# Host-laid-out inputs, routing beside the last attention group, and keys spread batch by batch

## The edit

The host hands over x, the context (as it is and transposed), the weights (already transposed and stacked) and the constants in the layouts of SBUF, and puts the output back in order. All setup transpositions go, with their copies; a bias row becomes a product with a whole constant tile. The splits of the first experts' weights move to GpSimd, beside A. Values are stored head by head, so that a transfer between SBUF buffers moves runs of 512 bytes instead of 32. Seeds and weights of later stages are loaded piece by piece beside B. The first group's routing is interleaved with the last attention group. GpSimd makes the spread keys in C, one product per batch, two batches ahead, into two buffers; the split of the last experts' weights moves from C to B.

```diff
         xl = sb("xl", [P, 2 * GT], F32R)
         xf = sb("xf", [P, GT], F32, place["xl"])
-        KS = sb("KS", [P, NB * HK], F32R)
-
-        wraw = sb("wraw", [P, 4, P], F32, place["KS"])
-        w13raw = sb("w13raw", [P, 17 * P], F32, place["KS"] + 16 * P)
-        w2raw = sb("w2raw", [P, NB * 64 + 128], F32, place["KS"] + 16 * P + 4 * 17 * P)
-        VS = sb("VS", [P, NB, NC * VW])
+        KS = sb("KS", [P, 2, HK], F32R)
+        QS = sb("QS", [P, NHG * GT], F32R)
+        VX = sb("VX", [P, 2 * NC * P + 704])
+
+        VS = sb("VS", [P, NC, 3, NB, HD])
         WBH = sb("WBH", [P, 17 * P], F32R)
         WBL = sb("WBL", [P, 17 * P], F32R)
-        UPH = sb("UPH", [P, 8 * 2 * P], F32R, place["WBH"])
-        UPL = sb("UPL", [P, 8 * 2 * P], F32R, place["WBL"])
+        UPH = sb("UPH", [P, 8 * 2 * P], F32R)
+        UPL = sb("UPL", [P, 8 * 2 * P], F32R)
         W2T = sb("W2T", [P, 9, P])
         sg = sb("sg", [P, 2, GT])
...
-        Vn = sb("Vn", [P, NB, P])
-        bctx = sb("bctx", [1, NB * S])
-        ct = sb("ct", [P, P], F32, place["bctx"])
+        Vn = sb("Vn", [P, NH, NB, HD])
+        ct = sb("ct", [P, P])
         CR = sb("CR", [P, RING, GT], F32, place["CN"])
...
+        CB = sb("CB", [P, 4 * P + 28])
+        I, B0 = CB[:, 0:P], CB[:, P:2 * P]
+        bvr, tgbo = CB[:, 2 * P:3 * P], CB[:, 3 * P:4 * P]
+        gbr, cols = CB[:, 4 * P:4 * P + 16], CB[:, 4 * P + 16:4 * P + 20]
+        tg, mask4 = CB[:, 4 * P + 20:4 * P + 24], CB[:, 4 * P + 24:4 * P + 28]
         xn = sb("xn", [P, GT])
-        WX = sb("WX", [P, 3, P])
+        W4 = sb("W4", [P, 4, P])
+        WX = W4[:, 1:4, :]
...
         def _(sp):
-            def load_x(g, signal):
-                sp.dma_start(X[:, g * GT:(g + 1) * GT].rearrange("p (b d) -> p b d", b=GB),
-                             x[g * GB:(g + 1) * GB].rearrange("b t d -> t b d")).then_inc(signal, 16)
-
-            sp.dma_start(I[:], ident).then_inc(in_id, 16)
-            sp.dma_start(CN[0:S, :, :], ctx.rearrange("b s d -> s b d")).then_inc(in_ctx, 16)
-            load_x(0, in_x0)
-            raw = w13raw[:, 0:16 * P].rearrange("p (u j d) -> p u j d", u=2, j=8)
-            for e in range(2):
-                for u in range(2):
-                    src = w13[e::2, 64 * u:64 * u + 64, :].rearrange("j i d -> i j d")
-                    sp.dma_start(raw[64 * e:64 * e + 64, u], src).then_inc(in_w13, 16)
-
-            sp.dma_start(w13raw[0:64, 16 * P:17 * P], w13_s[64:P, :]).then_inc(in_w13, 16)
-            sp.dma_start(w13raw[64:P, 16 * P:17 * P], w13_s[0:64, :]).then_inc(in_w13, 16)
-            load_x(1, in_x)
-            sp.dma_start(w2raw[:, 0:NB * 64].rearrange("p (e i) -> p e i", e=16),
-                         w2.rearrange("e d i -> d e i")).then_inc(in_w2, 16)
-            for n in range(2):
-                sp.dma_start(w2raw[:, NB * 64 + 64 * n:NB * 64 + 64 * n + 64], w2_s).then_inc(in_w2, 16)
-            sp.dma_start(cols[:, 1:2], bq.unsqueeze(1)).then_inc(in_col, 16)
-            sp.dma_start(cols[:, 2:3], bk.unsqueeze(1)).then_inc(in_col, 16)
-            load_x(2, in_x)
-            load_x(3, in_x)
-            sp.wait_ge(vs_zero, 1)
-
+            def load_x(g):
+                sp.dma_start(X[:, g * GT:(g + 1) * GT], x[:, g * GT:(g + 1) * GT]).then_inc(in_x[g], 16)
+
+            load_x(0)
+            for g in range(NG):
+                sp.dma_start(cT[:, g * GS:(g + 1) * GS], ctxT[:, g * GS:(g + 1) * GS]).then_inc(in_ct[g], 16)
+            for g in range(1, NG):
+                load_x(g)
+            sp.dma_start(w13raw[:], w13).then_inc(in_w13, 16)
+            sp.dma_start(W2T[:], w2).then_inc(in_w2, 16)
             sp.wait_ge(vs_zero, 1)
             sp.wait_ge(v_done, NG)
             for h, c, row, key, n in pieces:
-                col = c * VW + (h % UH - chunk_head(c)) * HD
-                sp.dma_start(VS[row:row + n, :, col:col + HD],
-                             Vn[key:key + n, :, h * HD:(h + 1) * HD]).then_inc(in_vs, 16)
+                sp.dma_start(VS[row:row + n, c, h % UH - chunk_head(c)], Vn[key:key + n, h]).then_inc(in_vs, 16)
+
+            def later_load(n):
+
+                if n < 4:
+                    at = n % 2 * (NC * P // 2)
+                    half = slice(at, at + NC * P // 2)
+                    sp.dma_start(VX[:, n // 2 * NC * P:(n // 2 + 1) * NC * P][:, half],
+                                 vs_seed[:, half]).then_inc(in_seed, 16)
+                elif n < 8:
+                    sp.dma_start(upraw[:, (n - 4) * GT:(n - 3) * GT], up[:, (n - 4) * GT:(n - 3) * GT]).then_inc(in_up, 16)
+                elif n < 10:
+                    sp.dma_start(downw[:, 4 * (n - 8):4 * (n - 7), :], down[:, 4 * (n - 8):4 * (n - 7), :]).then_inc(
+                        in_up, 16)
 
             def weight_rows(m, g):
...
                                      at[m.per * k + e:m.per * k + e + 1, :].to_broadcast([n, GT])).then_inc(
                                          ring_in[k % RING], 16)
+                    if m is mB and m.units * g + k >= RING:
+                        later_load(m.units * g + k - RING)
 
             sp.wait_ge(a_pv, START + NG)
             for g in range(NG):
                 weight_rows(mB, g)
-            sp.wait_ge(ks_done, NG * NHG * HG)
-            for n in range(2):
-                sp.dma_start(VX[:, n * NC * P:(n + 1) * NC * P], vs_seed).then_inc(in_seed, 16)
             sp.wait_ge(mB.h_done, START + NG * mB.units)
-            sp.dma_start(upraw[:].rearrange("p (e n) -> p e n", e=8),
-                         up.rearrange("e k n -> k e n")).then_inc(in_up, 16)
-            sp.dma_start(downw[:], down.rearrange("e k n -> k e n")).then_inc(in_up, 16)
-            sp.wait_ge(up_split, 2 * NG)
             for g in range(NG):
                 weight_rows(mD, g)
             for g in range(NG):
                 sp.wait_ge(x_done, START + mD.x_base + g + 1)
-                sp.dma_start(out[g * GB:(g + 1) * GB].rearrange("b t d -> t b d"),
-                             X[:, g * GT:(g + 1) * GT].rearrange("p (b d) -> p b d", b=GB)).then_inc(stored, 16)
+                sp.dma_start(out[:, g * GT:(g + 1) * GT], X[:, g * GT:(g + 1) * GT]).then_inc(stored, 16)
             sp.wait_ge(stored, 16 * NG)
 
...
             nc.gpsimd.memset(RK[:].bitcast(F32), 0.0)
-            nc.gpsimd.memset(RQ[:].bitcast(F32), 0.0)
-            nc.gpsimd.memset(ones[:], 1.0).then_inc(built, 1)
-            pool.dma_start(graw[0:16, :], gate_w).then_inc(in_gw, 16)
-            pool.dma_start(graw[16:24, :], router_w).then_inc(in_gw, 16)
-            pool.dma_start(cols[:, 0:1], b0.unsqueeze(1)).then_inc(in_b0, 16)
-
-            for dst, src in ((tg[:, 0:2], g_xattn), (tg[:, 2:4], g_ffn)):
-                pool.dma_start(dst, src.partition_broadcast(P)).then_inc(in_small, 16)
+            nc.gpsimd.memset(RQ[:].bitcast(F32), 0.0).then_inc(built, 1)
+            nc.gpsimd.memset(VS[:], 0.0).then_inc(vs_zero, 1)
 
             def inv_std(n):
                 pool.wait_ge(var_rdy, n)
                 nc.gpsimd.tensor_tensor(rstd[:], ve[:], mhalf[:], ALU.pow).then_inc(rstd_rdy, 1)
 
-            def spread_keys(g, split_terms):
-
-                for s in split_terms:
-                    keys = kr[:, s, bass.ds(g * GS, GS)].rearrange("p (b k) -> p b k", b=GB)
-                    dst = KS[:, bass.ds(g * (GB * HK), GB * HK)].rearrange(
-                        "p (b s h k) -> p b s h k", b=GB, s=NHG, h=HG)[:, :, s]
-                    for h in range(HG):
-                        nc.gpsimd.tensor_tensor(dst[:, :, h], keys,
-                                                mask4[:, h:h + 1].unsqueeze(2).to_broadcast([P, GB, S]),
-                                                ALU.mult).then_inc(ks_done, 1)
+            def expand_keys(n, par, first=False):
+
+                if not first:
+                    pool.wait_ge(c_sc, NHG * (n - 1))
+                keys = kr[:, :, bass.ds(n * S, S)].unsqueeze(2).to_broadcast([P, NHG, HG, S])
+                heads = mask4.unsqueeze(1).unsqueeze(3).to_broadcast([P, NHG, HG, S])
+                nc.gpsimd.tensor_tensor(KS[:, par, :].rearrange("p (s h k) -> p s h k", s=NHG, h=HG), keys, heads,
+                                        ALU.mult).then_inc(ks_done, 1)
+
+            def split_w13(n):
+
+                part = slice(n * GT, min(17 * P, (n + 1) * GT))
+                nc.gpsimd.tensor_copy(WBH[:, part], w13raw[:, part]).then_inc(w_split, 1)
+                wait_apart(pool, w_split, 2 * n + 1)
+                nc.gpsimd.tensor_tensor(WBL[:, part], w13raw[:, part], WBH[:, part].bitcast(F32),
+                                        ALU.subtract).then_inc(w_split, 1)
 
             pool.wait_ge(built, 1)
             inv_std(1)
-            for dst, src in ((bvr[:], bv), (tgbo[:], bo), (gbr[:], gate_b)):
-                pool.dma_start(dst, src.partition_broadcast(P)).then_inc(in_small, 16)
-            nc.gpsimd.memset(VS[:], 0.0).then_inc(vs_zero, 1)
```

(198 more changed lines are left out.)

193 lines of the change are left out of this document (55 added, 138 removed).

## The program it belongs to

```python
# x: 16 x 128 x 128; ctx: 16 x 77 x 128; g: two pairs of gates
x = x + tanh(g_xattn[0]) * attention0(layernorm(x), ctx)   # one head, keys = values = ctx
x = x + tanh(g_ffn[0])   * experts16(layernorm(x))         # sigmoid, top 4 of 16, plus a shared one
x = x + tanh(g_xattn[1]) * attention1(layernorm(x), ctx)   # 16 heads of 8, with Wq, Wk, Wv, Wo
x = x + tanh(g_ffn[1])   * experts8(layernorm(x))          # softmax, top 2 of 8

def attention0(query, info):
    q = einsum('bsq,hq->bsh', query, W) + b
    return softmax(q @ info.T) @ info

def experts16(x):
    scores = sigmoid(x @ gate_w.T)
    idx = top_k(scores + gate_b, 4)
    w = 2.5 * scores[idx] / sum(scores[idx])
    return sum(w_e * (swiglu(x @ w13_e.T) @ w2_e.T)) + swiglu(x @ w13_s.T) @ w2_s.T

def attention1(x, ctx):
    q, k, v = x @ Wq.T + bq, ctx @ Wk.T + bk, ctx @ Wv.T + bv
    return heads(softmax(q @ k.T / sqrt(8)) @ v) @ Wo.T + bo
```

## Baseline

| | us |
|---|---|
| median of 3 runs (lowest, highest) | 352.36 (352.06, 352.9) |
| profiled execution, its own time | 349.74 |
| its span | 347.9 |
| PE busy | 303.9 (87%) |
| DVE busy | 264.4 (76%) |
| ACT busy | 170.2 (49%) |
| POOL busy | 108.1 (31%) |
| X<-in_x, median from issue to landing | 4.8 |
| POOL products of the key spread, 64 | 47.1 |

### One profiled run, no edit

How to read it: one execution, slowest core, us unless ns; L and a number is a source line. 1 busy time by engine, 2 the same in 40 slices (tenths; PEclk the granted TensorE clock), 3 DMA queues, 4 the chain that set the end, 5 groups by cost and what they waited for, 6 DMA issues and landing times.

```text
span 347.9 us, 5912 instructions
## 1 busy us (share of the span) xinstructions
PE 303.9 (87%) x1543; PEld 225.6 (65%) x1543; DVE 264.4 (76%) x738; ACT 170.2 (49%) x441; POOL 108.1 (31%) x186
## 2 busy tenths in 40 slices
PE   1898997599998989976898888888987999999995
PEld 1476875366664756744776877877875667676662
DVE  0777697899789998675478778769786877968562
ACT  2343675142423324338588788788882323332421
POOL 5601488703406951052223524424401010100000
PEclk9998798999999999998999999999999999999999
DMA  7931342340523304526000000000003315162461
GB/s 169 200 83 11 24 26 17 95 151 5 183 60 98 117 32 131 170 96 183 0 3 0 1 2 1 0 0 3 1 3 122 122 43 171 32 191 53 151 183 30
DMA packets 44335, 25.78 MB, mean 74 GB/s; under 512 B 25085, under 2 KB 35829, under 8 KB 44309
## 3 DMA queue, kind: packets, MB, share of 16 engines
q1 hardware_dynamic: 43333, 25.00, 27.2%
q10 hardware_dynamic: 720, 0.33, 0.5%
q0 software_dynamic: 256, 0.15, 0.3%
HBM read 23.59 MB, written 1.25 MB: 71 GB/s over the span
## 4 chain that ended last, share of the span: by engine, by line
PE 48%; DVE 21%; SPq 12%; ACT 7%; issue 7%; DMA 3%; DVEq 1%; ACTq 0%
PE bank L593 18%; PE Ybank L615 11%; SPq L297 7%; PE bank L761 4%; DVE sg L1289 4%; DVE hb L1296 3%; ACT PX L1025 2%; DVE cmx L1384 2%; DVE recT L1400 2%; DVE st L1125 2%; SPq L286 1%; PE bank L734 1%; PE Tb L509 1%; DVE xn L1139 1%; PE bank L745 1%
## 5 line engine op out<-in xcount | busy, mean ns | idle before, releaser
L935 ACT ACTIVATE sg<-bank 128x512 f32<-128x512 f32 x64 | 38.1, 597 | 75.5 <-PE bank L593 55.5
L356 POOL TENSOR_TENSOR rstd<-ve,mhalf 128x4 f32<-128x4 f32 x16 | 16.2, 1014 | 129.7 <-DVE ve L1132 129.7
L1296 DVE TENSOR_TENSOR hb<-sg,CR 128x512 f32<-128x512 f32 x64 | 46.6, 728 | 12.6 <-issue 4.9
L365 POOL TENSOR_TENSOR KS<-kr,mask 128x308 fp32r<-128x308 f32 (+1 forms) x64 | 47.1, 771 | 3.0 <-ACT kr L924 3.0
L1289 DVE TENSOR_TENSOR sg<-sg,bank 128x512 f32<-128x512 f32 x64 | 43.5, 680 | 4.5 <-ACT sg L935 2.4
L1384 DVE TENSOR_REDUCE cmx<-bank 128x4 f32<-128x308 f32 x64 | 28.3, 472 | 17.3 <-PE bank L734 17.0
L593 PE MATMUL bank<-xh,WBH 128*128 128x512 f32 x68 | 34.5, 508 | 5.7 <-DVE sg L1289 4.9
L593 PE MATMUL bank<-xh,UPH 128*128 128x512 f32 x64 | 36.2, 565 | 0.0
L615 PE MATMUL Ybank<-hb,W2T 128*128 128x512 f32 x64 | 33.1, 598 | 3.3 <-DVE hb L1296 3.3
L615 PE MATMUL Ybank<-hb,downw 128*128 128x512 f32 x64 | 33.0, 599 | 0.1
L1025 ACT ACTIVATE PX<-bank,cmx 128x77 f32<-128x77 f32 x128 | 29.3, 354 | 0.0
(11 more groups left out here) (210 smaller groups left out, 642.5 us busy)
## 6 DMA issues: line engine op xcount, KB each, us to landing
CR<-comb_rows SPq DMA_DIRECT2D x64, 128.0 KB, 3.0
CR<-comb_rows SPq DMA_DIRECT2D x32, 256.0 KB, 3.3
VX<-in_vs_seed SPq DMA_DIRECT2D x2, 640.0 KB, 5.0
X<-in_x SPq DMA_DIRECT2D x4, 256.0 KB, 4.8
w13raw<-in_L_ffn_w SPq DMA_DIRECT2D x4, 256.0 KB, 8.4
upraw<-in_L_ffn_up_proj SPq DMA_DIRECT2D x1, 1024.0 KB, 5.4
out_x<-X SPq DMA_DIRECT2D x4, 256.0 KB, 3.7
CN<-in_ctx SPq DMA_DIRECT2D x1, 616.0 KB
```

The source lines that it names most:

```text
L365: nc.gpsimd.tensor_tensor(dst[:, :, h], keys, mask4[:, h:h + 1].unsqueeze(2).to_broadcast([P, GB, S]), ALU.mult).then_inc(ks_done, 1)
L935: A(sg[:, k % 2, :], Gb[k % 2][:], ACT.Silu).then_inc(m.s_done, 1)
L1296: V.tensor_tensor(hb[:, k % 2, :], sg[:, k % 2, :], CR[:, k % RING, :], ALU.mult).then_inc(m.h_done, 1)
```

## On the chip

Run time went down by 4.0%.

The changed kernel takes 338.39 us (median of 4, 337.07 to 339.97); the kernel before took 352.63 us (median of 4, 352.06 to 352.98). The ratio is 0.960, 95% interval 0.955 to 0.965: 14.2 us faster. The forecast of 336 us was 2.4 us too low, inside its range of 329 to 343.

What follows compares the result with a forecast made beforehand. The prediction took three stretches to matter: setup, hand-over from attention to first experts, and stage three with new GpSimd work. 352.4 - 14 - 3 + 2 gave about 337 us, put at 336 for shorter later loads; range 329 to 343.

Steps and rivals of the forecast that it cites:

- Setup: Before the first attention scores: their matmuls start at about 13 us instead of 27.41, minus 14 us.
- Attention and hand-over: From first attention scores to the first experts' landed weight rows: minus 2 us, and minus 1 more including the first expert group.
- routing first and long value copies: From router's sum to landed weight rows: 11.5 us instead of 13.5 with VectorE routing first and 512-byte value runs, minus 2.
- 26.9 us from scores to router's sum unchanged: Attention, from first scores to the router's sum at 54.30 us: body hardly changed, so no gain counted.
- less interference: First expert group, counted together with the wider output store: minus 1 us.
- a lower clock in attention: From first scores to router's sum: clock may fall since TensorE has less to do before; no size given.
- Stage three: GpSimd's 16 key products, some 2.8 us a batch, fit its buffers but share something with VectorE: plus 2 us.
- The way to slower: Stage three: GpSimd overruns each batch and VectorE's work doubles, adding over 20 us, about 358 us; chance of slower 0.02.
- The last 1 us: Loads further in: a shorter setup may also shorten them, so 336 us instead of about 337.

## Afterwards

### Why the time was forecast about right, though two of its parts were not

**The main cause.** The kernel got 14.2 us faster because the change takes two things off the way to the first experts. TensorE no longer transposes context and weights ahead of the first attention scores, and GpSimd no longer spreads keys beside attention. With the transpositions, their copies and the bias row put back into the changed kernel, the first scores start at 25.98 instead of 15.28 us and the kernel takes 344.7 instead of 337.3 us. With 24 of the old spreads added on top, the first store of the experts' weight rows comes 3.3 us later again, and the kernel takes 351.6 us, close to the 352.4 of the kernel before. The difference of the last two steps is 6.8 us by the medians, 4.5 by the ratios to the kernel before (0.995 and 0.982), and about 4 between executions at like mean clocks (347.6 to 348.9 against 343.7 and 343.9 us). So the transpositions are about half of the gain and the spreads 3 to 7 us of it; that the sum comes out at the kernel before is in part the lower clock of most executions with the spreads, and up to 4 us stay without a cause.

**Setup, forecast at minus 14.** The reason was right: with inputs laid out, one load, the statistics, one power and one transposition are left. The size was not: 11.4 us in the first trace, 12.1 in a second. The step that failed was to count only data that the scores need. The copy of the normalised rows ends near 12.3 us, and the scores start at 16.05 instead of the 13 that were forecast. TensorE works in order, and its program puts the score weights of two later groups and the first values ahead of them, 11.64 to 15.4 us. Which part of the setup mattered was shown by the kernel before with all the new loads and its transpositions kept: scores at 25.59 instead of 27.41 us, and 351.0 us, a gain of 1.4. There the first normalisation fell from 5.32 to 1.12 us, since GpSimd no longer issues loads and clears a buffer beside it, and TensorE's list of transpositions, with the PSUM copies between them, set the time all the same.

**Attention and hand-over, forecast at minus 2 for routing first and long value copies, with 26.9 us from scores to router's sum unchanged, and minus 1 for less interference.** From scores to the first row store the kernel before took 34.1 us and the changed one 31.1, but to the landing of the first rows the gain was 1.7 us (2.2 in the second trace), and to the first weighting of the experts 0.6 (0.3). So neither the terms nor, where it counts, the sum fits: VectorE's first normalisation of stage B (the first experts), stretched by the first two key products on GpSimd, ends after the rows have landed. Routing in its old order on all three engines gave a store at 47.20 us against 47.17, and 337.7 us: it is worth nothing. Value copies in runs of 512 bytes alone, in the kernel before, gave 351.1 against 352.4 us (ratio 0.993 to 1.001) and no earlier store. ScalarE did stand for these copies until 59.0 us, as the forecast read, but GpSimd's spreads and the normalisation behind them ended about as late. What shortened the way to the store was interference, which the forecast had placed in the first expert group, as a part of 1 us, and not in attention and the router. The 26.9 us from scores to sum, forecast as unchanged, were 26.0 and went back to 27.2 with the spreads added; the 7.2 us from sum to store were 5.1 and went back to 7.0. A spread on GpSimd holds VectorE's short operations between SBUF buffers: with spreads added, a copy of 16 columns took 0.68 instead of 0.17 us, and an addition of 64 columns 0.66 instead of 0.22, each on the way from the router's sum to its weights. The forecast also feared a lower clock in attention, since TensorE has less to do before it. From 20 to 40 us the granted clock was 1.00 in the changed kernel and 0.83 before; it fell to 1.2 GHz only during the first group's routing, from 43 us on, as TensorE stood (0.02 us busy between 43 and 44).

The Trainium skill, "SBUF — State Buffer", section "Who interferes with whom", says that a VectorE copy, cast or tensor_scalar in a 2-port mode, or a VectorE instruction with two SBUF inputs beside a GpSimd one that reads SBUF, is blocked for the other engine's whole instruction when that one was issued first. This case agrees: the added spreads read SBUF and take 0.71 to 0.74 us each, and the copy and the addition came out about half a microsecond longer. Not every such instruction did: a subtraction of 308 columns with two SBUF inputs, between the two, took 0.47 us against 0.46. By the same section of the Trainium skill a reduction never contends on this chip; the traces agree, as a reduction of 308 columns out of SBUF took 0.46 us beside the spreads and without them.

**Stage three, forecast at plus 2.** It was 0 to 0.7 us by the two traces of the changed kernel (101.99 us before; 102.73 and 101.95), and leaving the key products out moved the time by 0.6 to 1.7 us, with runs that overlap. A product took 2.26 us rather than the estimated 2.8. The reason for the 2 us, that VectorE would be held, carried too far: a normalisation that reads and writes SBUF is held, but most of VectorE's time in this stage is reductions and additions out of PSUM and reciprocals, which took 471, 475 and 943 ns before and 472, 475 and 943 ns after. The way to slower that the forecast named, over 20 us from VectorE's work doubling, fails at the same step.

**Not in the forecast.** The later loads, now between the weight rows of stage B, cost 1.6 to 2.7 us by the medians: issued with the setup instead, they gave 335.7 us, and each of its four executions was below each of the changed kernel's eight. The traces show 0.7 us of it up to the end of stage B; the rest came with a higher clock in stage D, and whether the loads had a part in that isn't known. The first two key products stand beside the first normalisation of stage B and stretch it to 3.41 us, so that the first experts' weighting starts at 55.93 although its rows are there at 54.77.

The forecast of 336 us thus came near the measured 338.4 by errors that partly cancel, and that part is luck. Setup was put 1.9 to 2.6 us too large and the hand-over 2.4 to 2.7 too large up to the first weighting, and stage three was 1.3 to 2 us cheaper than forecast. From the first weighting to the end of stage B, to which the sum gave no term of its own, the changed kernel lost 0.6 us in the first trace and gained 2.1 in the second (90.38 and 87.75 us, 89.83 before). The last 1 us that the forecast took off, because the setup might shorten later loads, shows in no run; the later loads made the rows late instead.

### What to carry to other kernels

Layout work that a host can do is worth what the first consumer waits for it, not what its instructions cost: here 10 us at the start carried through as 7 to 9 us at the end, while better loads alone brought 1.4. A step that ends earlier pays only if nothing else ends as late: here 2.9 us gained at the first row store were 0.6 at the first use of the rows. After such a cut, look at what the engine's own program still puts ahead of the first use, since data that is there early meets an engine that is in order. Put heavy GpSimd reads of SBUF beside stretches in which VectorE reads PSUM or reduces, and keep them off chains of short SBUF-to-SBUF steps such as a router.

### What the runs showed of the hardware that was not expected

- VectorE's four short normalisations took 5.32 us in the setup of the kernel before, beside three GpSimd issues of loads and a clearing of 3,840 columns (3.32 us); with both moved away they took 1.12. So GpSimd work that doesn't read a tensor can hold such operations too; which of the two did more wasn't separated. Beside the first two key products the four took 3.41 us, close to 1.12 plus the 2.26 of one product.
- On GpSimd two mask products of 1,232 columns in a row took 4.48 us, 2.24 each, where twenty of 308 columns in a row took 13.74, so 2.75 for four (with another form of broadcast).
- The queue's issue itself gets dearer with short runs: 24 value copies took 25.45 us to issue in runs of 32 bytes and 18.73 in runs of 512.
- The time exceeds the span by 1.8 us in the executions of the kernel before and of the changed one with the transpositions put back, and by 2.4 to 3.3 in the eight of the changed kernel. So 0.6 to 1.5 us of the gain in the span isn't in the time. Why was not found.
